# Second cross attention of a two-layer perceiver: both exponentials of a step ahead of both roundings, and a separate semaphore for the output weights

## The edit

In a step of ScalarE's program the exponential of tile 2G+1 is issued before the rounding of tile 2G-2 and no longer behind it. The load of the output weights counts on a semaphore of its own, `wo_in`, so that TensorE's value products wait for the value weights alone, and ScalarE waits for the output weights only ahead of rounding them. ScalarE's copy of the outputs of group LAST-2 goes ahead of that rounding.

```diff
-            wo_hi, wo_lo = sem("wo_hi"), sem("wo_lo")
+            wo_in, wo_hi, wo_lo = sem("wo_in"), sem("wo_hi"), sem("wo_lo")
...
-                            sp.dma_start(wo, a["L1_xattn_w_o"].rearrange("(h p) o -> p h o", p=P)).then_inc(v_in, 16)
+                            sp.dma_start(wo, a["L1_xattn_w_o"].rearrange("(h p) o -> p h o", p=P)).then_inc(wo_in, 16)
...
                     exponentials(2 * G)
+                    exponentials(2 * G + 1)
                     high(2 * G - 2)
-                    exponentials(2 * G + 1)
                     if g == 1 and b >= 1:
                         keys(b, 0)
                     high(2 * G - 1)
-                act.wait_ge(v_in, 32)
+                outputs(LAST - 2)
+                act.wait_ge(wo_in, 16)
                 nc.scalar.copy(wo2[0], wo).then_inc(wo_hi, 1)
-                outputs(LAST - 2)
                 attended(0)
                 attended(1)
                 high(2 * LAST)
...
-                pe.wait_ge(v_in, 32)
+                pe.wait_ge(v_in, 16)
                 pe.wait_ge(exp_ready, HP * B)
                 values(0)
                 values(1)
```

## The program it belongs to

```python
def _L1_xattn_ref(query, key, value, w_q, w_k, w_v, w_o):
    HIDDEN, HEADS, HEAD_DIM = 256, 16, 64
    B, Q, _ = query.shape
    Kl = key.shape[1]
    scale = HEAD_DIM ** (-0.5)
    q = (query @ w_q).reshape(B, Q, HEADS, HEAD_DIM).transpose(0, 2, 1, 3)
    k = (key @ w_k).reshape(B, Kl, HEADS, HEAD_DIM).transpose(0, 2, 1, 3)
    v = (value @ w_v).reshape(B, Kl, HEADS, HEAD_DIM).transpose(0, 2, 1, 3)
    scores = jnp.einsum('bhqd,bhkd->bhqk', q, k) * scale
    attn = jax.nn.softmax(scores, axis=-1)
    out = jnp.einsum('bhqk,bhkd->bhqd', attn, v)
    out = out.transpose(0, 2, 1, 3).reshape(B, Q, HEADS * HEAD_DIM)
    return out @ w_o

x = x + _L1_xattn_ref(_layernorm(x), ctx_1024, ctx_1024, w_q, w_k, w_v, w_o)
```

## The kernel as it stood

| | before |
|---|---|
| time, median of 3 runs | 1002.84 us (1001.79 to 1004.36) |
| profiled execution: time, span | 992.0 us, 990.0 us |
| busy PE, DVE, ACT, POOL | 93%, 64%, 50%, 29% |
| mean granted clock of TensorE | 0.98 |

### Its profile

The page is one execution under the profiler, slowest core; times in us unless marked ns, Lnnn a source line. Parts: engine busy times, 40 slices in busy tenths (PEclk is TensorE's granted clock), DMA queues, the critical chain, the costliest instruction groups (busy, mean ns, idle before and its releaser), DMA issues. The chain is left out here.

```text
span 990.0 us, 20220 instructions
## 1 busy us (share of the span) xinstructions
PE 917.6 (93%) x8260; PEld 746.3 (75%) x8260; DVE 632.6 (64%) x833; ACT 498.3 (50%) x716; POOL 282.3 (29%) x219
## 2 busy tenths in 40 slices
PE   8999999788889998979999989999989989997996
PEld 7888888665679994668898989888878857566554
DVE  5677777767544334678788878788878741377211
ACT  4777776452566653544646454545454431412331
POOL 2000000022124433034445454536262420421101
PEclk9999999999999999999999999999999989997998
DMA  5211110021123215078787969596868670699994
GB/s 153 86 53 48 48 48 5 3 65 29 39 75 95 88 41 170 1 206 216 221 219 223 235 191 254 180 255 192 247 181 245 190 226 1 205 318 285 351 327 124
DMA packets 103847, 151.91 MB, mean 153 GB/s; under 512 B 11009, under 2 KB 84434, under 8 KB 103762
## 3 DMA queue, kind: packets, MB, share of 16 engines
q1 hardware_dynamic: 102930, 148.35, 51.6%
q0 software_dynamic: 832, 2.36, 0.8%
HBM read 114.50 MB, written 36.18 MB: 152 GB/s over the span
## 5 line engine op out<-in xcount | busy, mean ns | idle before, releaser
L186 PE MATMUL ps<-f_pT_hi,f_cN_hi 128*128 128x256 f32 x512 | 147.8, 289 | 18.0 <-issue 10.0
L186 PE MATMUL ps<-f_pT_lo,f_cN_hi 128*128 128x256 f32 x512 | 147.5, 288 | 0.0
L186 PE MATMUL ps<-f_pT_hi,f_cN_lo 128*128 128x256 f32 x512 | 146.3, 286 | 0.0
L1829 POOL TENSOR_TENSOR f_pT_lo<-f_pT_lo,f_pT_hi 128x1024 fp32r<-128x1024 f32 x31 | 74.7, 2408 | 197.5 <-ACT f_pT_hi L1869 197.5
L186 PEld LDWEIGHTS ps<-f_pT_hi,f_cN_hi 128*128 128x128 f32 x512 | 97.8, 191 | 26.4 <-issue 25.9
L445 DVE SCALAR_TENSOR_TENSOR a_u<-ps,a_floor,a_cap 128x1024 f32<-128x1024 f32 x64 | 79.2, 1279 | 47.2 <-PE ps L540 46.8
L1869 ACT CAST f_pT_hi<-f_pT_lo 128x1024 fp32r<-128x1024 f32 x64 | 67.1, 1049 | 64.6 <-DMA f_pT_lo<-f_turned_rows 64.4
L186 PEld LDWEIGHTS ps<-f_pT_hi,f_cN_lo 128*128 128x128 f32 x512 | 98.9, 193 | 0.0
L186 PEld LDWEIGHTS ps<-f_pT_lo,f_cN_hi 128*128 128x128 f32 x512 | 98.0, 191 | 0.5
L356 ACT ACTIVATE a_pr<-a_u,a_nb 128x1024 f32<-128x1024 f32 x64 | 73.8, 1153 | 42.7 <-DVE a_u L445 41.5
L1597 ACT ACTIVATE xn<-ps,e_negmax 128x1024 f32<-128x1024 f32 x32 | 35.7, 1117 | 117.9 <-DVE e_negmax L1602 117.8
(11 more groups left out here) (413 smaller groups left out, 2282.4 us busy)
## 6 DMA issues: line engine op xcount, KB each, us to landing
f_turned_rows<-f_turned SPq DMA_DIRECT2D x64, 512.0 KB, 3.5
f_pT_lo<-f_turned_rows SPq DMA_DIRECT2D x256, 128.0 KB, 3.4
k_w<-in_L_ffn_W SPq DMA_DIRECT2D x30, 1024.0 KB, 14.3
a_ctxT<-in_ctxT SPq DMA_DIRECT2D x16, 512.0 KB, 4.4
d_w<-in_L_ffn_w SPq DMA_DIRECT2D x32, 256.0 KB, 2.7
e_raw<-in_ctxT SPq DMA_DIRECT2D x8, 1024.0 KB, 6.6
e_raw<-in_ctx SPq DMA_DIRECT2D x32, 256.0 KB, 5.8
k_b<-in_L_ffn_b SPq DMA_DIRECT2D x14, 256.0 KB, 11.5
```

The source lines that it names most:

```text
L186: last = nc.tensor.matmul(out, a[i], b[j], start=start and n == 0, stop=stop and n == 2, skip_group_check=skip)
L1829: nc.gpsimd.tensor_tensor(moved(pT_lo, n), moved(pT_lo, n).bitcast(F32), moved(pT_hi, n).bitcast(F32), ALU.subtract).then_inc(lo_pool, 1)
```

## On the chip

Faster: a run takes 2.6% less time than it did.

| | before | after |
|---|---|---|
| time, median | 1002.32 us (4 runs, 995.28 to 1004.36) | 974.21 us (4 runs, 971.76 to 977.81) |
| profiled execution: time, span | 992.0 us, 990.0 us | 977.81 us, 975.9 us |
| mean granted clock of TensorE | 0.98 | 0.975 |

The ratio after to before is 0.9735, 95% interval 0.9677 to 0.9792: faster by some 26 us of 1,000, twice the 12 us that were forecast, and outside the range. The two profiled executions differ by only 14 us; executions of the kernel before spread over 992 to 1009 us, and the profiled one was the shortest of them.

What follows compares the result with a forecast made beforehand. The prediction took TensorE for the limit, with other engines costing time only where it runs dry. Terms of 5 + 3 + 6 = 14 us, cut to about 12 us for losses elsewhere, gave 991 us, range 984 to 999 us.

Steps and rivals of the forecast that it cites:

- The wait: Long loop: VectorE waits 45.8 us in 22 places for the second exponential; the change starts it up to some 3 us sooner.
- the loop's term: Long loop: TensorE stalls behind VectorE's rounding remainder shrink, saving 5 us, plus 3 us for low-clock dips after idling.
- 5 us of stalls: Long loop: about three quarters of 6.9 us, TensorE's three stalls behind VectorE's remainder, counted as saved.
- 3 us of clock: Long loop: lower granted clock after idle stretches, 1.6 us lost at one; 3 us added for two to three dips.
- The end: Value products after the loop: lifting 3.5 us idling and 3.0 us low clock, all but half a microsecond, 6 us.
- some will come back: Whole kernel: some of the 14 us returns as short ScalarE waits or lower clock elsewhere, leaving about 12 us.
- The strongest way to the other side: Loop: GpSimd's remainder slips every step, TensorE stalls 0.15 us in 31 steps beyond savings: about 1007 us; slower 0.04.

## Review

### Why the prediction was wrong in size

**The main cause of the outcome** is the order of ScalarE's work in the loop: with the two exponentials taken ahead of the roundings and nothing else changed, the kernel took 976.5 us against 1000.4, ratio 0.9753 (0.967 to 0.9836), nearly all of the whole change's 0.9735. In the old order each step's second exponential (tile 2G+1) stood 0.95 us behind its first rounding (tile 2G-2), which in three of a batch's four steps waited for its tile to come back from HBM. VectorE's division, transpose, remainder and next maximum followed from that exponential without a wait, and the next tiles' exponentials, writes and fetches from those: lateness was handed on from step to step in a ring with a mean period of 12.0 us in one trace and 12.3 in another, against 11.3 us of TensorE's own work in a step. That the order is the cause is shown; which link of the ring sets its period is read from traces alone, and it differs from step to step. In the changed kernel the second exponential starts 0.1 us after its maximum in three of a batch's four steps and 0.45 us after it in the fourth (means), with no rounding of its own step before it.

**The wait was forecast rightly.** The prediction said that the second exponential waits behind a rounding whose transfer is late, that VectorE's remainder comes late through it, and that the stalls of TensorE would shrink. They did: 16.8 us idle in the loop before, 6.8 after.

**The step that failed is the loop's term: the prediction held TensorE for the limit and sized the gain as a few single stalls.** It took 5 us of stalls and 3 us of clock from them, 8 us; with the order alone the timed runs gave some 24. In the traces of the kernel before and of the changed one the idle time fell by 10.0 us, and the time at the low clock from 6.8 to 3.4 us, worth 1.7. Three things are in the gap:

- It counted only the 6.9 us that the list of waits puts down to VectorE's remainder. Another 8.6 us of the same stretch stood under "issue", 11 times, and were left out. In the timeline VectorE's remainder ended 0.10 to 0.15 us before TensorE's restart in all 16 stalls of that trace at the head of an output group, whatever the label: they were one kind of wait. The Trainium skill, in "Perfetto Trace Analysis", section "Per-engine timelines", says that the profiled window of a VectorE instruction ends when its writes are acknowledged, and that a semaphore's way to the waiting engine lies outside it. The trace agrees, with 0.10 us from one engine's end to the other's start.
- It took TensorE for the limit that is only interrupted. With 8 of 48 output matmuls left out of each step, 24 us of its work in the loop, the kernel before took 996.7 us against 999.2, ratio 0.9982 (0.9952 to 1.0011): the idle time grew instead, to 43.4 us. Late steps were the rule, so the gain was the distance between two paces in every step, not the sum of a few stalls.
- It sized everything on one execution. That one took 992.0 us, while 19 later runs of the same kernel had a median of 1000.4 us and spread from 994.6 to 1009.2. A second trace with the old order in the loop, of a kernel with the weights' semaphore alone changed, had 365.1 us for it, not 357.0, with 21.6 us of idle time and 13.7 us at low clock. That execution, 997.0 us, lay at the median of its kernel's runs, and the early exponential's loops, 342.4 and 344.2 us, lie 21 to 23 us under it, close to the timed gain. In the two profiled executions the gain is 14 us, close to the 14 us that the prediction summed before it took some off; the timed gain is 28 us by the medians, 26 by the ratio. Over 26 steps the two traces of the old order differ by 9.0 us, and 6.9 us of that lie between a batch's first step and its second, where the write of the even tile (2G) to HBM took 7.3 us to land in the one and 8.4 in the other (means) and the fetch waited for it. Why it lands later in some executions was not settled. Nor does a later fetch decide: the kernel before with the even tile's fetch from HBM issued 0.65 us later got 10 to 12 us slower, and the changed one about 8 us, which doesn't tell a ring from a mere delay.

**The end was sized rightly in the traces, and not resolved in the timed runs.** The prediction gave 6 us to the value products that waited for weights they don't read: 3.5 us of wait and 3.0 us of slow clock behind it. In the traces the stretch from the last output of the loop to the end of the projection fell from 45.9 to 39.9 us, and the two sets of products both take 3.70 us. With this part alone, though, the time fell by about 4 us, ratio 0.9959 (0.9915 to 1.0004).

**The reduction by "some will come back" went the wrong way.** The forecast of 12 us took 2 us off a sum of 14. What did come up as a new wait in the loop, GpSimd's remainder of a new batch's context, was 6.0 us in four stalls, and it stood inside the gain: idle time fell by 10.0 us all the same. In the kernel before it had ended 1.2 us ahead of TensorE's restart at the same place of a batch, next in line behind VectorE's remainder. The stretch behind the projection, whose code is the same, took 150.9 us against 146.6 in the two traces; in the other runs with the code of this stretch unchanged it lies between 143 and 149 us, so this is spread between executions.

**The strongest way to the other side came about at a batch's start alone.** It had GpSimd's remainder slip with the first rounding and TensorE stall for it in every step. The first rounding does start 1.1 us or more behind the second exponential now, but GpSimd's remainder of the rounded tile was never what TensorE waited for. Of GpSimd's work only the remainder of the context at a batch's start was, and there the slip did cost, within the 6.0 us: in the longest of the four stalls, 2.7 us, the first rounding waited 5.5 us for its transfer and began at 529.90, GpSimd took the tile's remainder at 531.03 and the context's right behind it at 533.39, and TensorE went on at 535.81.

### What to carry to other kernels

Before a stall is sized, ask whether the late instruction depends, through a buffer or a transfer, on its own turn of the step before: if it does, the distance between the period of that ring and the busiest engine's work counts in every step, and a busy share of 93% does not show it. Follow each link back to what it waited for, step by step: here a late rounding came from VectorE's work in one place and from a write that landed late in another. Count waits by what the program waits for and by when that ended, not by the label alone, and let the range reach out to the timed runs where the profiled execution lies at their edge. On an engine whose program is worked off in order, as ScalarE's here, put work that is ready ahead of work that waits for a round trip through HBM.

### What the runs showed of the hardware

The early exponential lets VectorE's second division begin sooner in GpSimd's remainder, and the division gets slower by it. In the changed kernel's timeline:

```profile
737.32 0.75 DVE L1610 TENSOR_SCALAR xn<-xn,e_total 128x1024 f32<-128x1024 f32 x1
...
739.23 2.40 POOL L1829 TENSOR_TENSOR f_pT_lo<-f_pT_lo,f_pT_hi 128x1024 fp32r<-128x1024 f32 x1 [3.43 <-ACT f_pT_hi L1869]
...
739.50 2.69 DVE L1610 TENSOR_SCALAR xnT<-xnT,e_total 128x1024 f32<-128x1024 f32 x1
```

The same division of 128x1024 elements takes 0.75 us alone, 1.69 us where it began 1.26 us into GpSimd's subtraction (the kernel before, at 784.72), and 2.69 us where it began 0.27 us into it. In both cases it ends some 0.55 us after the subtraction. The Trainium skill, in "SBUF — State Buffer", section "SBUF: two separate sides", says that a VectorE instruction in a mode with two ports and a GpSimd instruction hold a shared pair of ports as an exclusive lock, for which the later one waits. The trace agrees: the division ends soon after GpSimd's subtraction does. From the second exponential to the end of the transpose it takes 6.5 us in two of a batch's four steps (means), against 4.5 us before, and the change pays all the same.

An idle stretch of about 2 us can cost twice. In the kernel before, the output group behind the 2.30 us stall took 7.49 us, the usual one 5.98, with TensorE's clock at its lower level for 3.4 us from 779.8 us on. In the trace of the old order with the weights' semaphore alone, four such stretches fell into the loop, each beginning 0.5 to 0.7 us after a group's restart after 1.9 to 2.4 us of idling; two other stalls of 2.4 us were followed by none.
